# A graph convolution and attention block: smaller edge groups, paired one-hot comparison, x in halves, transfers of 112 and 13 partitions

### Which function is being tuned?

```python
x = x + gnn(layernorm(x))
x = x + ffn(layernorm(x))    # routed attention of 8 heads, three times, and an MLP

def gnn(x):
    edge_weight = sigmoid(edge_attr @ conf_w.T + conf_b)[:, 0]
    deg = zeros(1250).at[src].add(1.0)
    dis = where(deg > 0, rsqrt(deg), 0)
    norm = dis[src] * dis[dst] * edge_weight
    out = zeros_like(x).at[dst].add(x[src] * norm[:, None])
    return out @ lin_w.T + lin_b
```

### Which lines change?

- A group has 3 chunks instead of 5, and its window 15 nodes instead of 25; the ring of keys has 10 places instead of 6.
- The one-hot rows are 126 wide and compared in FP16 in pairs, with the value stored twice so that the innermost two elements lie side by side; all ten parts of 33 chunks are made this way on DVE (before: three of five parts of 66 on DVE, two as differences on ACT and a comparison on DVE).
- x comes in two halves of five tiles, is counted in two halves, and is normalised by ACT instead of GpSimd.
- `lin_w` is split by ACT and GpSimd before x is normalised; `adj_sum` is zeroed by DVE (3 tiles) and ACT (7) instead of GpSimd.
- The root of the degrees is made by ACT and GpSimd, with Ln and Exp in place of Sqrt; DVE goes on to the loop. ACT evicts y one tile later.
- Transfers of 125 partitions (x, x1, x0) are issued as 112 and 13; the bias is added tile by tile with a signal for each tile; small loads move from ACT's queue to SP's, behind the first weights.

```diff
-GC = 5
+GC = 3
 NG = EC // GC
-WIN = 25
+WIN = 15
 KW = WIN * NT
 NS = N + WIN
-RING = 6
-HOT_PARTS = 5
+RING = 10
+HOT_PARTS = 10
+HOT = 126
+FULL = 112
+HALVES = [(0, NT // 2), (NT // 2, NT)]
+ZERO_DVE = 3
...
-        lo_hot = view(QKV, F16, EC, TP, parts=TP)
+        lo_hot = view(QKV, F16, EC, HOT, parts=TP)
...
         def source_hots(vector, part):
             n_, c = EC // HOT_PARTS, part_chunks(part)
-            vector.tensor_tensor(lo_hot[:, c, :], src_half[0][:, c].unsqueeze(2).broadcast_to([TP, n_, TP]),
-                                 iota[:, 0:TP].unsqueeze(1).broadcast_to([TP, n_, TP]), ALU.is_equal).then_inc(lo_ready, 1)
+            shape = [TP, n_, HOT // 2, 2]
+            vector.tensor_tensor(lo_hot[:, c, :].rearrange("p c (a b) -> p c a b", b=2),
+                                 lo_twice[:, c, :].unsqueeze(2).broadcast_to(shape),
+                                 iota[:, 0:HOT].rearrange("p (a b) -> p a b", b=2).unsqueeze(1).broadcast_to(shape),
+                                 ALU.is_equal).then_inc(lo_ready, 1)
...
-            sp.dma_start(xb, A["x"].rearrange("(t p) d -> p t d", p=TP)).then_inc(xr_in, 16)
+            for i, (s, e) in enumerate(HALVES):
+                sp.dma_start(xb[0:FULL, s:e, :], x_in_tiles[0:FULL, s:e, :]).then_inc(xr_in[i], 16)
+                sp.dma_start(xb[FULL:TP, s:e, :], x_in_tiles[FULL:TP, s:e, :]).then_inc(xr_in[i], 16)
...
-            sp.dma_start(x1_d.rearrange("t p d -> p t d"), x1).then_inc(spilled, 16)
+            sp.dma_start(x1_d[0:FULL], x1[0:FULL]).then_inc(spilled, 16)
+            sp.dma_start(x1_d[FULL:TP], x1[FULL:TP]).then_inc(spilled, 16)
             sp.wait_ge(x0_ready, NT)
-            sp.dma_start(x0_d.rearrange("t p d -> p t d"), x0).then_inc(spilled, 16)
+            sp.dma_start(x0_d[0:FULL], x0[0:FULL]).then_inc(spilled, 16)
+            sp.dma_start(x0_d[FULL:TP], x0[FULL:TP]).then_inc(spilled, 16)
...
-            g.memset(adj_sum, 0.0).then_inc(adj_zeroed, 1)
-            pool.wait_ge(x_normal, 1)
-            for t in range(NT):
-                g.tensor_scalar(xs[:, t, :], xs[:, t, :], mv[:, t, 0:1], rstd[:, t:t + 1], ALU.subtract,
-                                ALU.mult).then_inc(x_normal, 1)
+            pool.wait_ge(w_loaded, 16)
+            pool.wait_ge(lin_high, 1)
+            link(g.tensor_scalar(w_in, w_in, WS, 1.0, ALU.mult, ALU.mult))
+            link(g.tensor_tensor(WL[0], w_in, WH[0], ALU.subtract))
+            pool.sem_inc(w_taken, 1)
+            pool.sem_inc(w_split, 1)
+
+            pool.wait_ge(deg_read, 1)
+            link(g.tensor_scalar(linked[:, :], deg[:, :], 0.0, None, ALU.is_gt))
+            link(g.tensor_scalar(deg[:, :], deg[:, :], 1.0, None, ALU.max))
+            pool.sem_inc(deg_safe, 1)
+            pool.wait_ge(deg_root, 1)
+            link(g.tensor_tensor(deg_newton[:, :], dis[:, :], dis[:, :], ALU.mult))
+            link(g.tensor_tensor(deg_newton[:, :], deg_newton[:, :], deg[:, :], ALU.mult))
+            link(g.tensor_scalar(deg_newton[:, :], deg_newton[:, :], -0.5, 1.5, ALU.mult, ALU.add))
+            link(g.tensor_tensor(dis[:, :], dis[:, :], deg_newton[:, :], ALU.mult))
+            link(g.tensor_tensor(dis[:, :], dis[:, :], linked[:, :], ALU.mult))
+            pool.sem_inc(dis_ready, 1)
+            link(g.tensor_scalar(dis_s[:, :], dis[:, :], 1.0 / WS, 1.0, ALU.mult, ALU.mult))
+            pool.sem_inc(dis_ready, 1)
...
-            split(LIN)
...
-            pool.wait_ge(xr_in, 16)
             pool.wait_ge(linb_in, 16)
-            for t in range(NT):
-                last = g.tensor_tensor(xb[:, t, :], xb[:, t, :], bb[0][0:TP, :], ALU.add)
-            link(last)
-            pool.sem_inc(xb_ready, 1)
+            for i, (s, e) in enumerate(HALVES):
+                pool.wait_ge(xr_in[i], 32)
+                for t in range(s, e):
+                    g.tensor_tensor(xb[:, t, :], xb[:, t, :], bb[0][0:TP, :], ALU.add).then_inc(xb_ready, 1)
             pool.wait_ge(accF_done, FBASE["SPK"])
...
                 if t + 2 < NT:
                     x_turn(t + 2)
-                if t == 2:
-                    degrees(2, 2)
-                if t == 5:
-                    degrees(3, 3)
-            degrees(4, 4)
+                    degrees(t + 2)
...
             with pe.Fori(0, edges, EC) as e0:
                 for c in range(EC):
                     pe.wait_ge(key_made, e0 + (c + 1))
                     for half in (1, 0):
-                        last = mm_(window_acc(c // GC), lo_hot[:, c, :], key_halves[:, c % RING, :, half],
+                        last = mm_(window_acc(c // GC), lo_hot[:, c, 0:TP], key_halves[:, c % RING, :, half],
                                    start=(c % GC == 0 and half == 1), stop=(c % GC == GC - 1 and half == 0))
                     last.then_inc(hot_free, 1)
...
-            def differences(first, count):
-                for c in range(first, first + count):
-                    at = slice(c, c + 1)
-                    a_(lo_hot[:, at, :], iota[:, 0:TP].unsqueeze(1), ACT.Identity, scale=-1.0, bias=src_lo[:, at]).then_inc(lo_diff, 1)
-
-            n_ = EC // HOT_PARTS
-            act.wait_ge(consts, 1)
-            act.wait_ge(src_ready, 1)
-            differences(3 * n_, 40)
+            act.wait_ge(zero_made, 1)
+            for t in range(ZERO_DVE, NT):
+                last = a_(adj_sum[:, t, :], zero_col[:, :].broadcast_to([TP, NS]), ACT.Copy)
+            last.then_inc(adj_zeroed, 1)
+            act.wait_ge(w_loaded, 16)
+            a_(WH[0], w_in, ACT.Copy, scale=WS).then_inc(lin_high, 1)
...
+            def normalise(t):
+                a_(xs[:, t, :], xs[:, t, :], ACT.Identity, scale=rstd[:, t:t + 1], bias=nmr[:, t:t + 1]).then_inc(x_normal, 1)
...
+            half_root(0)
+            act.wait_ge(x_scale, 1)
+            normalise(0)
+            normalise(1)
             for t in range(NT):
                 act.wait_ge(x_transposed, t + 1)
                 if t >= 2:
                     act.wait_ge(y_done, t - 1)
                 a_(x_turned[t % 2][0], PS[:, 2048 + 512 * (t % 2):2048 + 512 * (t % 2) + KD * TP].rearrange("p (k n) -> p k n", n=TP),
                    ACT.Copy).then_inc(xT_high, 1)
-                more = min(10, EC - done)
-                differences(done, more)
-                done += more
-                act.wait_ge(y_done, t + 1)
-                a_(xs[:, t, :], PS[0:TP, O_BANK - 512 + 512 * (t % 2):O_BANK - 512 + 512 * (t % 2) + D], ACT.Copy).then_inc(y_copied, 1)
-            root(dis[:, :], dis[:, :])
+                if t == 0:
+                    half_root(1)
+                if t + 2 == HALVES[1][0]:
+                    act.wait_ge(x_scale, 2)
+                if t + 2 < NT:
+                    normalise(t + 2)
+                if t >= 1:
+                    y_out(t - 1)
+            y_out(NT - 1)
+            act.wait_ge(deg_done, 1)
+            a_(deg[:, :], DEG, ACT.Copy).then_inc(deg_read, 1)
+            act.wait_ge(deg_safe, 1)
+            a_(dis[:, :], deg[:, :], ACT.Ln).then_inc(deg_log, 1)
+            act.wait_ge(deg_log, 1)
+            a_(dis[:, :], dis[:, :], ACT.Exp, scale=-0.5).then_inc(deg_root, 1)
             act.wait_ge(dis_ready, 1)
...
+            v.tensor_copy(lo_twice, src_lo.unsqueeze(2).broadcast_to([TP, EC, 2]))
+            link(v.tensor_copy(hi_twice, src_hi.unsqueeze(2).broadcast_to([TP, EC, 2])))
             dve.wait_ge(consts, 1)
-            v.tensor_tensor(hi_hot, src_half[1].unsqueeze(2).broadcast_to([TP, EC, NT]),
-                            iota[:, 0:NT].unsqueeze(1).broadcast_to([TP, EC, NT]), ALU.is_equal).then_inc(hi_ready, 1)
             source_hots(v, 0)
+            dve.wait_ge(dstg_in, 16)
+            v.tensor_reduce(dmm[:, 0:1], dst_g, AX.X, ALU.min)
+            v.tensor_reduce(dmm[:, 1:2], dst_g, AX.X, ALU.max).then_inc(bounds_ready, 1)
+            pairs_ = [TP, EC, NT // 2, 2]
+            v.tensor_tensor(hi_hot.rearrange("p c (a b) -> p c a b", b=2), hi_twice.unsqueeze(2).broadcast_to(pairs_),
+                            iota[:, 0:NT].rearrange("p (a b) -> p a b", b=2).unsqueeze(1).broadcast_to(pairs_),
+                            ALU.is_equal).then_inc(hi_ready, 1)
+            source_hots(v, 1)
             dve.wait_ge(attr_in, 16)
             dve.wait_ge(conf_in, 16)
             link(v.tensor_scalar(ew, attr[:, 0, :], confw[:, 0:1], None, ALU.mult))
             link(v.scalar_tensor_tensor(ew, attr[:, 1, :], confw[:, 1:2], ew, ALU.mult, ALU.add))
             v.scalar_tensor_tensor(ew, attr[:, 2, :], confw[:, 2:3], ew, ALU.mult, ALU.add).then_inc(logit_ready, 1)
...
-            dve.wait_ge(x_in, 16)
-            statistics(xs)
-            def compared(part, subtracted):
-                dve.wait_ge(lo_diff, subtracted * (EC // HOT_PARTS))
-                v.tensor_scalar(lo_hot[:, part_chunks(part), :], lo_hot[:, part_chunks(part), :], 0.0, None,
-                                ALU.is_equal).then_inc(lo_ready, 1)
-
```

(189 more changed lines are left out.)

21 lines of the change are left out of this document (8 added, 13 removed).

### What does the profiler show before the change?

How to read it: one execution, slowest core, us unless ns; L and a number is a source line. 1 busy time by engine, 2 the same in 40 slices (tenths; PEclk the granted TensorE clock), 3 DMA queues, 4 the chain that set the end, 5 groups by cost and what they waited for, 6 DMA issues and landing times.

```text
span 1727.7 us, 37662 instructions
## 1 busy us (share of the span) xinstructions
PE 1495.3 (87%) x15270; PEld 887.7 (51%) x15270; DVE 1110.7 (64%) x1632; ACT 733.0 (42%) x1035; POOL 434.2 (25%) x232
## 2 busy tenths in 40 slices
PE   2186888584999999998999998999999998699898
PEld 2154444352445565564545555544655655455565
DVE  8416997345558888874548885856988884646200
ACT  2155001014116777782227766124787885221000
POOL 3602000201721122126101113423121124476200
PEclk9987999796999999999999999999999998899999
DMA  3000001003200000001100000120000000211000
GB/s 114 0 1 1 1 2 38 28 17 127 73 25 2 2 2 2 2 2 49 55 1 2 3 2 2 49 84 31 2 2 3 2 2 26 85 48 55 25 27 26
DMA packets 15919, 44.20 MB, mean 26 GB/s; under 512 B 3375, under 2 KB 3625, under 8 KB 13078
## 3 DMA queue, kind: packets, MB, share of 16 engines
q1 hardware_dynamic: 13514, 39.18, 6.7%
q10 hardware_dynamic: 2251, 2.85, 0.5%
HBM read 34.35 MB, written 7.68 MB: 24 GB/s over the span
## 4 chain that ended last, share of the span: by engine, by line
PE 64%; DVE 15%; issue 8%; ACT 4%; POOL 4%; DMA 3%; DVEq 2%; SPq 0%; ACTq 0%; POOLq 0%
PE PS L662 18%; PE PS L695 8%; PE PS L769 7%; PE PS L786 7%; PE PS L677 4%; PE PS L845 4%; PE PS L708 3%; DVE arena L1264 3%; DVE arena L1381 3%; PE PS L849 2%; PE PS L847 2%; PE PS L618 2%; ACT arena L1041 2%; PE PS L771 2%; DVE arena L376 2%
## 5 line engine op out<-in xcount | busy, mean ns | idle before, releaser
L662 PE MATMUL PS<-arena 128*128 128x512 f16 (+1 forms) x1728 | 315.9, 345 | 34.4 <-POOLq L487 21.7
L1381 DVE TENSOR_REDUCE arena<-PS 128x2 f32<-128x1024 f32 (+7 forms) x316 | 313.2, 998 | 32.7 <-PE PS L786 25.2
L1032 ACT ACTIVATE arena<-PS 128x1024 f32<-128x1024 f32 (+4 forms) x324 | 266.4, 822 | 113.4 <-PE PS L771 82.5
L506 POOL TENSOR_TENSOR arena<-arena 128x708 f16<-128x708 f32 (+9 forms) x81 | 136.3, 1683 | 670.4 <-ACT arena L1041 670.4
L1371 DVE TENSOR_TENSOR arena<-arena 128x708 f16<-128x708 f32 (+7 forms) x243 | 239.6, 986 | 61.6 <-ACT arena L1041 59.0
L1041 ACT ACTIVATE arena<-arena 128x1024 f16<-128x1024 f32 (+4 forms) x324 | 275.4, 851 | 0.0
L662 PEld LDWEIGHTS PS<-arena 128*128 x1728 | 170.6, 99 | 179.4 <-issue 45.1
L845 PEld LDWEIGHTS PS<-arena 128*128 128x128 f16 (+1 forms) x2040 | 183.3, 97 | 122.1 <-issue 90.6
L845 PE MATMUL PS<-arena 128*128 128x65 f16 (+1 forms) x2040 | 220.6, 195 | 24.9 <-DVE arena L1416 13.9
L769 PE MATMUL PS<-arena 64*128 64x354 f16 (+8 forms) x1944 | 218.4, 330 | 2.3 <-ACT arena L1049 2.1
L847 PE MATMUL PS<-arena 128*128 128x64 f16 (+1 forms) x2040 | 218.2, 192 | 0.0
(11 more groups left out here) (189 smaller groups left out, 1611.1 us busy)
## 6 DMA issues: line engine op xcount, KB each, us to landing
x_spill<-arena SPq DMA_DIRECT2D x2, 2500.0 KB
arena<-x_spill SPq DMA_DIRECT2D x2, 2500.0 KB
arena<-in_tm_w SPq DMA_DIRECT2D x4, 1024.0 KB, 4.9
arena<-in_up_w SPq DMA_DIRECT2D x4, 1024.0 KB, 5.2
arena<-in_dn_w SPq DMA_DIRECT2D x4, 1024.0 KB, 4.9
arena<-in_sp_w SPq DMA_DIRECT2D x3, 1024.0 KB, 5.0
arena<-in_cr_w SPq DMA_DIRECT2D x3, 1024.0 KB, 4.8
arena<-in_x ACTq DMA_DIRECT2D x1, 2500.0 KB
```

What stands on the lines that cost most here:

```text
L662: last = mm_(PS[:, b * ACC + s:b * ACC + e], w[:, k, ds(m * 128, 128)], v[:, k, s:e], start=(k == 0 and i == 0), stop=(k == KD - 1 and i = ...
L1032: a_(e32[u % 3][0:rows_, :, 0:e - s], PS[0:rows_, at:at + 1024].rearrange("p (h c) -> p h c", h=2)[:, :, 0:e - s], ACT.Exp).then_inc(S["ex ...
L1381: v.tensor_reduce(part_max[g % 2][0:rows_, :, t - CHUNKS[c][0], r], PS[0:rows_, at0:at0 + 1024].rearrange("p (h c) -> p h c", h=2)[:, :, 0 ...
```

### How fast was the old version?

| what | us |
|---|---|
| time, median of 3 runs (lowest, highest) | 1729.1 (1727.87, 1729.47) |
| the profiled execution's own time | 1729.5 |
| span of the profile | 1727.7 |
| PE, DVE, ACT, POOL busy over the span | 1495.3, 1110.7, 733.0, 434.2 |
| start of the first `y_product` | 86.3 |
| end of the last degree product | 147.4 |
| edge loop, first key to its last step | 151.3 to 287.6 |
| first eviction after the loop | 324.7 |
| first product of the attention stage (L662) | 435.7 |

### What was predicted before the run?

The prediction took the phases as serial, each bound by another engine, with DVE bounding the edge loop. Gains of 63 + 20 + 21 + 13 = 117 us gave 1612 us, range 1588 to 1645.

### What happened to the run time?

The kernel now needs 5.4% less time.

The kernel after the change takes 1635.11 us (median of 4 runs, 1634.26 to 1636.29) against 1728.65 us; the ratio is 0.9459, 95% interval 0.9443 to 0.9476. Its profiled span is 1634.2 us, 93.5 us shorter. The prediction was 1612 us, range 1588 to 1645.

The account below looks back on a forecast made before the run.

Parts of the forecast that it names:

- 117 us predicted: Whole kernel: sum of four gains, 63 + 20 + 21 + 13 us, giving 1612 us; chance of faster 0.96.
- I predicted 63 us: Graph stage ahead of the edge loop: earlier first product, shorter ten products, no degree chain on DVE; together about 63 us earlier.
- The first product was put at 34 us: Graph stage: first x product estimated near 34 us instead of 86.3, with two half-size parts ahead on DVE.
- The ten products were put at 52 us: Graph stage: ten x products with more degree work between them, about 52 us instead of 61.
- predicted 20 us shorter: Edge loop, bound by DVE: 110 groups at 0.91 us, 100 us against 127; 20 us counted for a slow start.
- The price of a shorter key: Edge loop: at 1.06 ns an element, 100 columns fewer save about 0.1 us of each instruction; a key takes 0.21 us.
- a lower clock in the loop: Edge loop risk: a lower granted clock may make PE the limit, up to 50 us back; no separate chance given.
- Behind the loop: predicted 34 us: Behind the edge loop: 21 us from PE's ten tiles running through and 13 us from the earlier weight load.
- I had put 21 us on it: Behind the loop: ten tiles at 6.8 us behind 3 us of splitting end after 71 us instead of 92.
- not 13: Weight load of 19.96 us behind the two spills, ahead of attention: should land some 13 us earlier.
- The path to the other side: Edge loop runs twice at a low clock, two passes of about 150 us: some 1795 us; very unlikely, slower overall 0.03.

### Why was the prediction right on the direction, and where the edge loop missed it?

**The outcome.** The change made the kernel 94 us faster (1635.1 against 1728.7 us), against 117 us predicted. The time stayed inside the range because the stages ahead of the edge loop and behind it gave what was expected; the loop, from which 20 us were expected, gave nothing.

**Main cause of the gain: serial work ahead of the loop is gone (66.3 us of 93.5 in the span).** I predicted 63 us. The largest piece that was run alone is GpSimd normalising ten tiles before it splits the weights: with that work put back on GpSimd, ahead of its part of the split, the kernel took 1657.4 us, 22.3 more, and the first product started at 64.0 instead of 41.4 us. The paired comparison is worth 5.7 us: without pairs a part took 4.4 us instead of 2.2, and the first product started 3.9 us later. With transfers of 125 partitions whole the loop began 2.2 us later. Here the Trainium skill, "VectorE: DVE Perf Modes", in its section on the perf-mode tier table, gives a `tensor_tensor` of 16-bit values in SBUF two elements a cycle and one of FP32 values one; the traces have that factor within the 16-bit form, between pairs (2.2 us) and a value broadcast over the innermost dimension (4.4 us), so that the type alone did not bring it. These three pieces make some 29 of the 66 us. The other pieces (x in halves, the early weight split, the one-hot parts moved behind the first product, the degree chain taken from DVE) were not run alone; that they make the rest is read from the chain of waits and not shown by a run.

Inside this stage two steps missed in opposite directions. The first product was put at 34 us and started at 41.4. A load of 2 KB that the edge weights need (`confw`) landed only at 25.0 us behind larger ones, and DVE stood idle for 8.2 us before it; I had counted the small loads as free. And a third one-hot part (2.23 us) lies ahead of the first product, where I had counted two. The ten products were put at 52 us and took 47 (41.4 to 88.6). So the stage came out right partly by luck.

**The edge loop: predicted 20 us shorter, measured 4.2 us longer (140.5 against 136.3).** This is the step that failed: 110 groups of three chunks at 0.91 us each in place of 66 groups of five at 1.92. The clock did not cause it. One term was mis-sized and one was left out:

1. The price of a shorter key. I took 1.06 ns an element from the one-hot comparison and got 0.21 us for a key of 150 columns. Three keys take 0.88 us in the timeline and a single one 0.35, so they follow each other at (0.88 - 0.35) / 2 = 0.265 us; five keys of 250 columns took 1.68 us and a single one 0.40, which is 0.32 us. A hundred columns fewer save 0.055 us, half of what I took. The window addition fell from 0.41 to 0.31 us as I had it. DVE alone would then need 1.02 us a group and not 0.91: 110 x 0.11 = 12 us. The key reads and writes SBUF only; the same section of the Trainium skill, "VectorE: DVE Perf Modes", gives a `tensor_scalar` of FP32 in SBUF up to two elements a cycle. The slope seen here, 0.55 ns an element against 1.06 in the one-hot comparison, agrees with two elements against one.
2. The instruction queue of DVE. I put nothing on it. Before each window addition it loads the group's base into a register (0.30 us for the load alone in the chain of waits) and then handles checks and waits. Behind five long keys this was hidden: with groups of five DVE was busy for the whole of an 80 us stretch. Behind three short ones the addition starts only after the last key has ended, and the period is 1.15 to 1.16 us instead of 1.02. With a constant base in place of the load (the sums land at other nodes) and nothing else changed, the period fell to 1.02 us and the time to 1618.5 us, 16.6 less. So a queue step paid once for each group, made 110 times instead of 66, took what the shorter windows gave: 66 x 1.92 against 110 x 1.02 us would be 14.5 us less, and the queue takes 110 x 0.13 us and ten waits of 0.4, some 18 us. That leaves the loop some 4 us longer, and it took 3.5 us more than with groups of five and all other parts of the change (140.5 against 137 us).

**The clock.** I had named a lower clock in the loop as a risk of up to 50 us. It came: the granted clock was 0.50 (1.2 GHz) through the middle of the loop, where it had been 1.00 with windows of 250 columns. In the loop it cost nothing. With half of the loop's matmuls left out the time stayed (1636.1 us), and with the base made constant the loop got 17 us shorter at the same clock of 0.50. There it had no more room: TensorE was busy for 80.00 of 80 us, so a still shorter group might be held up by the clock, which no run tests. With groups of five and a clock of 1.00 the kernel took 1635.5 us, the same, but it reached the attention stage 3.5 us earlier and lost 2.8 us in it; 1 us of the 3.5 lies in the ten tiles of products right behind the loop (66.4 us instead of 67.4), where the clock was 0.88 instead of 0.72 from 226 to 240 us. The Trainium skill, "TensorE: Matmul & The Clock Gate", in its section on the clock gate, says that the slow state is the default and that activity releases it. The traces show both levels with TensorE busy for about the same time: 70.8 of 80 us at 0.50 with windows of 150 columns, and 71.2 of 80 us at 1.00 with windows of 250. What made the difference was not found.

**Behind the loop: predicted 34 us, measured 31.2.** The kernel no longer waits for x before it evicts: PE made its ten tiles in 67.4 us right behind the split, and the stretch to the last eviction got 21.6 us shorter; I had put 21 us on it. With whole transfers of 125 partitions the ten tiles stayed in one piece (67.7 us), so it is not the split of the transfers that did it; the halves and the signal for each tile were not put back alone. The weight load behind the spills has left the chain; the first product of the attention stage gained 9.6 us there and not 13. In its place the chain now holds DVE's split of the features, at work beside GpSimd's split of the weights: one cast took 4.60 us and one subtraction 3.02, against 0.81 and 1.46 for others of the same shape. No run took the two apart. With whole transfers of 125 partitions the kernel took 1648.0 us, 12.9 more: 7.9 us came at this weight load, which took 16.9 us, 2.2 ahead of the loop and 2.7 in the attention stage. The Trainium skill, "DMA: Bandwidth & Descriptors", in its section on why a DMA increments its semaphore by 16, says that a transfer runs on the largest number of engines up to 16 that divides the outer dimension of both sides; by that rule it is 5 for 125 partitions, 16 for 112 and 13 for 13. The measured shares agree: the DMA share while x arrived was 0.36 to 0.38 with 125 partitions (5 of 16 is 0.31, and a load of 256 KB ran beside it) and full with 112 and 13.

**The path to the other side** (a second pass of the loop) did not happen: the loop has 330 keys, one pass.

**What stays open.** In the loop DVE waits about 0.37 us in one group of ten (6.6 us with the first and last waits), which the profile puts down to TensorE. Half of TensorE's work did not shorten it (6.4 us), and with the base constant these waits were gone from the middle of the loop; so they come with the register load. Why they come in one group of ten was not found. Nor was it found why the attention stage took 1294.6 us with groups of five, where its code is the same, and 1294.5 with whole transfers, against 1291.7 to 1292.0 in all other kernels, the one before the change among them.

### What carries over to other kernels?

When a loop is cut into smaller pieces, count what is paid once for each piece, above all the register loads and waits in the instruction queue of the engine that sets the pace: they are not in the busy time, and they show once the work queued ahead of them is shorter than they are. Price a shorter instruction by the slope between two sizes of the same form, not by that of another operation. A transfer over 125 partitions is worth splitting where something waits for it or queues behind it; where other work already hides it, it is not. And compare two kernels at the end of the stage that was changed as well as in the whole time: a few us can come and go in stages that nobody changed.

### What did the runs show of the hardware that was not expected?

- A register load on DVE's queue took 0.30 us (median of 110) and the step behind it 0.18, and with the waits that follow they held a window addition back by 0.13 us a group. Right behind a stretch in which the engine had been slow, a few groups ran at 1.03 us before the period rose to 1.15 us; that the queue had run ahead and used up its lead would explain it, but no run shows it.
- While GpSimd was at work, DVE's three keys took 2.50 us instead of 0.88, and in the kernel before the change a cast of 330 elements took 7.04 us beside GpSimd's memset; in the kernel after it, with no memset there, the same cast took 0.33 us. The Trainium skill, "Advanced Engine Details and Errata", in its section on VectorE performance modes, says that DVE's second port to SBUF is shared with GpSimd; the window addition, which reads PSUM, kept its 0.30 us in the same stretch.
- At a granted clock of 0.50 TensorE did 471 matmuls of 150 columns in 80 us (one each 0.17 us, six in 1.02 us) once DVE's register loads were gone. At 408 in 80 us, with the loads in place, half the clock did not limit the loop.
